# Eight tile slots and four weight slots instead of nine and three in a four-layer graph kernel

### Which function is being tuned?

```python
h = jnp.maximum(_layernorm(x, axis=-1), 0.0); x = x + _L0_gnn_ref(h, adj, W, b, gamma, beta)
h = jnp.maximum(_layernorm(x, axis=-1), 0.0); x = x + _L1_gnn_ref(h, adj, W, b)
h = jnp.maximum(_layernorm(x, axis=-1), 0.0); x = x + _L2_gnn_ref(h, adj, W, B, mu, sigma)
h = jnp.maximum(_layernorm(x, axis=-1), 0.0); x = x + _L3_gnn_ref(h, adj, weight, bias)
# L0: degree-normalised adj @ (h W + b), batch norm, relu
# L1: x1 = swish((adj @ h) W + b); swish((adj @ x1) W + b)
# L2: mask = (adj < 0.5) & ~eye;  S = where(mask, exp(-(1/adj - 1/mu)**2 / (2 sigma**2)), 0);  S @ (h W + B)
# L3: (normalised (adj + I)) @ (h W) + bias
```

### What does the change do?

Two constants change. The on-chip memory stays the same (twelve 1 MB slots), but one slot moves from the tiles to the weights. The planner is run with the new numbers: the order of the products does not depend on them, while the slots, the radial steps, and the places of the loads do. In the first sweep and in layer 3 twelve slots serve tiles as before; in the second sweep nine instead of ten; from the first sweep of layer 1 to the end of layer 2 eight instead of nine.

```diff
-TILE_SLOTS = 9
-S_SLOTS = 3
+TILE_SLOTS = 8
+S_SLOTS = 4
```

### What does the profiler show before the change?

How to read it: one execution, slowest core, us unless ns; L and a number is a source line. 1 busy time by engine, 2 the same in 40 slices (tenths; PEclk the granted TensorE clock), 3 DMA queues, 4 the chain that set the end, 5 groups by cost and what they waited for, 6 DMA issues and landing times.

```text
span 1219.8 us, 9270 instructions
## 1 busy us (share of the span) xinstructions
PE 1169.7 (96%) x3221; PEld 537.8 (44%) x3221; DVE 820.9 (67%) x893; ACT 630.4 (52%) x488; POOL 104.4 (9%) x77
## 2 busy tenths in 40 slices
PE   1879999998999999999999999999999999999998
PEld 1444544444444444444445444444444444443334
DVE  6899981225766767677536677777476766769674
ACT  2222210003968988978736789878338496810000
POOL 2133300011400000000001000000111000000000
PEclk9989999999999999999999999999999999999999
DMA  9999987974697796869778455555765765686871
GB/s 362 420 420 422 420 355 268 376 270 181 231 377 293 283 392 252 321 233 345 297 285 345 170 175 186 183 190 196 291 242 204 267 239 205 230 287 242 334 269 52
DMA packets 52291, 338.73 MB, mean 278 GB/s; under 512 B 5749, under 2 KB 10774, under 8 KB 12054
## 3 DMA queue, kind: packets, MB, share of 16 engines
q1 hardware_dynamic: 42336, 303.06, 65.8%
q10 hardware_dynamic: 9910, 35.08, 7.3%
HBM read 305.60 MB, written 32.52 MB: 277 GB/s over the span
## 4 chain that ended last, share of the span: by engine, by line
PE 90%; DVE 4%; DMA 2%; ACT 1%; issue 1%; POOL 0%; SPq 0%; DVEq 0%; ACTq 0%
PE main L1623 49%; PE chain L1623 31%; PE chain L1642 3%; PE main L1642 3%; PE small L1658 2%; DMA tiles<-in_adj_dram 2%; DVE recips L1309 1%; PE small L1685 1%; DMA weights<-in_adj_dram 1%; PE main L1693 1%; ACT operand_a L1159 0%; PE small L1677 0%; DVE weights L1554 0%; PE small L1671 0%; ACT recips L1208 0%
## 5 line engine op out<-in xcount | busy, mean ns | idle before, releaser
L1623 PE MATMUL chain<-tiles,operand_b 128*128 128x512 f32 x632 | 288.1, 603 | 2.0 <-ACT operand_b L1116 2.0
L1623 PE MATMUL main<-tiles,operand_b 128*128 128x512 f32 x584 | 260.8, 596 | 0.3 <-ACT operand_b L1116 0.2
L1623 PE MATMUL main<-tiles,operand_a 128*128 128x512 f32 x512 | 225.4, 592 | 0.7 <-ACT operand_a L1152 0.7
L1562 DVE SCALAR_TENSOR_TENSOR weights<-tiles,weights 128x2048 f32<-128x2048 f32 x64 | 148.2, 2315 | 70.5 <-ACT weights L1218 70.3
L1623 PEld LDWEIGHTS chain<-tiles,operand_b 128*128 128x128 f32 x632 | 121.7, 194 | 153.5 <-issue 151.8
L1554 DVE TENSOR_TENSOR weights<-tiles,recips 128x2048 f32<-128x2048 f32 x64 | 148.0, 2312 | 57.6 <-ACT recips L1209 32.7
L1217 ACT ACTIVATE recips<-recips,radial 128x2048 f32<-128x2048 f32 x64 | 128.0, 2000 | 109.6 <-DVE recips L1556 102.5
L1623 PEld LDWEIGHTS main<-tiles,operand_b 128*128 128x128 f32 x584 | 109.5, 191 | 132.7 <-issue 131.4
L1556 DVE SCALAR_TENSOR_TENSOR recips<-weights,recips 128x2048 f32<-128x2048 f32 x64 | 146.7, 2292 | 2.2
L1623 PEld LDWEIGHTS main<-tiles,operand_a 128*128 128x128 f32 x512 | 96.2, 190 | 117.4 <-issue 116.6
L1208 ACT ACTIVATE recips<-tiles,tiny 128x2048 f32<-128x2048 f32 x64 | 127.6, 1993 | 7.4 <-DVE weights L1562 6.1
(11 more groups left out here) (173 smaller groups left out, 897.0 us busy)
## 6 DMA issues: line engine op xcount, KB each, us to landing
tiles<-in_adj_dram SPq DMA_DIRECT2D x230, 1024.0 KB, 6.8
kept_weights<-weights ACTq DMA_DIRECT2D x29, 1024.0 KB, 8.9
weights<-kept_weights SPq DMA_DIRECT2D x29, 1024.0 KB, 4.9
weights<-in_adj_dram SPq DMA_DIRECT2D x25, 1024.0 KB, 9.5
x<-in_x_dram SPq DMA_DIRECT2D x4, 512.0 KB, 14.7
tiles<-in_adj_dram SPq DMA_DIRECT2D x4, 512.0 KB, 19.6
weights<-degrees ACTq DMA_DIRECT2D x1, 2048.0 KB, 10.6
out_dram<-scratch ACTq DMA_DIRECT2D x7, 256.0 KB, 2.3
```

The source lines that it names most:

```text
L1562: nc.vector.scalar_tensor_tensor(out=t, in0=tile_of(s.visit), scalar=CUTOFF, in1=t, op0=ALU.is_lt, op1=ALU.mult).then_inc(weights_masked, 1)
L1623: last = nc.tensor.matmul(bank[:, :], operand_of[s.layer][:, B * s.j + b, :], moving[:, b, :], start=s.first and b == 0, stop=s.last and b ...
```

### What were the times without the change?

| what | before |
| --- | --- |
| time, median of 3 | 1219.64 us (1218.41 to 1221.23) |
| profiled execution, its own time | 1221.48 us |
| span in its profile | 1219.8 us |
| TensorE busy | 1169.7 us, 96% |
| VectorE busy | 820.9 us, 67% |
| ScalarE busy | 630.4 us, 52% |
| moved by DMA | 338.73 MB, mean 278 GB/s |
| `tiles<-in_adj_dram` | 230 loads of 1 MB, 6.8 us from issue to landing (median) |

### What was predicted before the run?

The prediction took TensorE to bound the kernel where the slots differ; 1.9 us off for the fourth weight slot and about 3 us on for the lost tile slot gave 1221 us, between 1217 and 1232.

### What happened to the run time?

The edit hardly moved the run time (+0.27%).

The kernel with eight tile slots and four weight slots takes 1223.02 us (median of 10 runs, 1222.06 to 1227.09) against 1220.55 us (10 runs, 1218.41 to 1221.41): a ratio of 1.0027, with a 95% interval of 1.0016 to 1.0037, or 2.5 us more by the medians. The ratio agrees with the means of the runs, 1223.50 and 1220.25 us, which lie 3.2 us apart. Its profiled execution took 1223.27 us with a span of 1221.5 us.

The account below looks back on a forecast made before the run.

Parts of the forecast that it names:

- TensorE bounds the kernel where the slots differ: Layer 1 to end of layer 2, 318 to 1050 us: TensorE busy 728.0 of 732 us, products in unchanged order.
- The fourth weight slot can return at most the 1.9 us wait for a weight tile: Layer 2: radial tiles may start one product earlier, stored ones load back earlier; 1.9 us off in the forecast sum.
- The 4.0 us of idle time between 690 and 1050 us: TensorE's idle time there, of which the fourth weight slot might return a part besides the 1.9 us.
- The lost tile slot makes loads later, and some leads fall under the landing time: Mostly starts of layer 1's second half and layer 2: loads one visit later, landing 6.8 us, about 3 us on.
- one visit: Lead lost per load with one tile slot fewer: one or two products, at about 3.4 us each.
- The wait of 14.9 us at the start stays: Start of the kernel: twelve slots serve the first sweep as before, so this 14.9 us wait stays.
- slower nearly as likely as the same: Whole kernel: chances of 0.42 for slower, 0.47 for the same, 0.11 for faster by over 0.2%.

### Why the prediction held in size and failed in its cause

**The cause of the outcome.** The change costs 2.5 us by the medians because the fourth weight slot lets the planner put one radial step of layer 2 (the Square and the Exp that make a weight tile) a product earlier in ScalarE's program, ahead of the copy of a transposed panel that TensorE needs at once. TensorE waited 3.59 us for that copy, where it had waited 1.95 us for the weight tile before. With nothing but this step moved in the kernel before, the ratio was 1.0027 (1.0018 to 1.0036), the same as with the whole change (1.0027); with nothing but this step put back in the kernel after, it was 1.0006 (0.9997 to 1.0015).

**Point by point.**

- *TensorE bounds the kernel where the slots differ, and the order of its products does not change.* Right: after the change it is still busy 726.3 of the 732 us from 318 to 1050 us.
- *The fourth weight slot can return at most the 1.9 us wait for a weight tile.* This step failed. The wait did go, but the prediction took a step that may start earlier for one that can only help. On an engine that works off its program in order, an earlier place also makes everything behind it wait. Here the step started at 686.32 us, as late as before (686.16), since VectorE's Newton step came no sooner. ScalarE sat idle for 5.60 us ahead of it, the copy ran at 690.26 instead of 683.83 us, and TensorE waited 3.59 us. So the fourth slot took 1.9 us away and brought 3.6 us. The 4.0 us of idle time between 690 and 1050 us, of which the prediction hoped to get a part beside this, held the 1.9 us wait already; the 2.1 us of it from 870 us on stayed.
- *The lost tile slot makes loads later, and some leads fall under the landing time, about 3 us in all.* The first half is right: with the lost tile slot alone, loads came 4.2 to 6.1 us later. The second half is wrong: that kernel took 1.0002 (0.9993 to 1.0011) of the time before, and no wait of TensorE for a tile came. The prediction set the lost lead, one visit, against one landing of 6.8 us, where the leads had to be read from the trace: the time from each landing to the first use. The shortest of them was 7.5 us before the change, 1.9 us after it, and 0.8 us with the tile slot lost alone: none fell under zero, so this term was 0 and not 3 us, with little to spare.
- *The wait of 14.9 us at the start stays, since twelve slots serve the first sweep as before.* Right: 15.1 us.
- *1221 us, in a range of 1217 to 1232, and slower nearly as likely as the same.* The measured 1223.02 us lies inside. The ratio of 1.0027 is slower by over 0.2%, to which the prediction gave 0.42, but its interval starts at 1.0016, so it is not sure on which side of that line it lies. The sum came near by luck: it took 1.9 us off for the fourth slot, which cost time, and put about 3 us on for the lost slot, which showed no cost.

**The size.** In the trace TensorE's stops at this place can be counted from start to start: it stood 3.75 us after the change (4.18 us between two starts that are 0.43 us apart elsewhere) and 2.11 us before it, so 1.6 us more. On one chip, the kernel before with nothing but the step moved was run beside two kernels with the step in its old place: the kernel after with it put back, and one that loses a tile slot alone. By their medians the first takes 1.6 and 1.8 us more (1222.97 against 1221.39 and 1221.20), which is that size; by their means it is 2.4 and 2.8 us (1223.54 against 1221.11 and 1220.78), because four of its eleven runs took 1223.92 to 1225.86 us, while no run of the other two took over 1222.52. The two with the step in its old place lie about 1 us over the median of the kernel before, with intervals of the ratio that include 1. So 1.6 us are shown in the traces; what the difference holds beyond that stays open.

One profile of each kernel would not have told this size, because of TensorE's clock after the stop. The kernel after, in stretches of 2 us (the clock is the third figure from the end):

```profile
692.00:694.00 2.00, 2.00 (x4) 0.97 (x4) 1.61 (x2) 1.97 (x2) 0.00 (x0) 0.50 0.00 0
694.00:696.00 2.00, 2.00 (x4) 0.73 (x4) 1.09 (x1) 2.00 (x3) 0.00 (x0) 0.67 0.00 0
696.00:698.00 2.00, 2.00 (x6) 0.82 (x5) 1.20 (x1) 1.97 (x2) 0.00 (x0) 1.00 0.00 0
```

The kernel before, whose stop ends at 693.5 us:

```profile
694.00:696.00 2.00, 2.00 (x5) 0.76 (x4) 1.24 (x1) 2.00 (x2) 0.00 (x0) 0.67 0.65 176
696.00:698.00 2.00, 2.00 (x4) 0.97 (x3) 1.05 (x1) 1.97 (x2) 0.00 (x0) 0.50 0.83 348
698.00:700.00 2.00, 2.00 (x5) 0.77 (x5) 0.99 (x1) 2.00 (x2) 0.00 (x0) 0.98 0.00 0
```

The kernel before with the one step moved, which stopped as long as the kernel after:

```profile
692.00:694.00 2.00, 2.00 (x7) 0.95 (x6) 1.66 (x2) 1.97 (x2) 0.00 (x0) 1.00 0.00 0
694.00:696.00 2.00, 2.00 (x6) 0.90 (x5) 0.67 (x1) 2.00 (x2) 0.00 (x0) 1.00 0.00 0
```

A clock of 0.50 is the lower level, 1.2 GHz of 2.4. In the first two executions it held for about four matmuls behind the stop (0.85 instead of 0.43 us each, some 1.7 us); in the third it did not fall at all. That is why the third shows a span only 0.1 us over that of before (1219.9 and 1219.8 us), while its median of 1222.97 us is 2.8 us higher than the 1220.15 us of the kernel before run beside it.

The Trainium skill says, in "PSUM — Partial Sum Buffer", section "Engine vs sequencer instructions", that the queues of ScalarE, VectorE and GpSimdE are strictly first in, first out. The trace agrees: TensorE had made the copy's input by about 684 us, yet ScalarE did nothing until the Square started at 686.32 us, and ran the copy behind the Square and the Exp at 690.26 us.

### What carries over to other kernels?

More buffers for one kind of work change the order of the programs, not the memory alone, wherever a planner places a step by the time its buffer comes free. Before moving a step earlier on an in-order engine, look at what stands behind it there and at when its own input comes: if the input comes no sooner, the step only holds up what follows. Price the loss of a prefetch slot by the lead between landing and first use, not by the landing time. Here loads came 4 to 6 us later without a wait of TensorE, because the shortest lead had been 7.5 us; with 0.8 us left of it, these runs do not show that a second slot could go as cheaply.

### What did the runs show of the hardware that was not expected?

The clock that TensorE is granted after a stop of some microseconds is not the same from one execution to the next. After the same stop of 3.6 us it fell to 0.50 in the kernel after and stayed at 1.00 in the kernel with the one step moved; after a stop of 1.95 us it fell in the kernel before and stayed at 1.00 in the two kernels that had the step in its old place. At 1.7 us each time, that is as large as the difference under study (1.6 us), so for a difference of this size single spans decide nothing and many runs are needed.
